# Last pair of ternary pieces turned three slots later, and eight x1 transposes moved ahead of the last maximum, in a conditioned feed-forward block

**Profiler page.** The page is one execution under the profiler, slowest core; times in us unless marked ns, Lnnn a source line. Parts: engine busy times, 40 slices in busy tenths (PEclk is TensorE's granted clock), DMA queues, the critical chain, the costliest instruction groups (busy, mean ns, idle before and its releaser), DMA issues.

```text
span 948.3 us, 13789 instructions
## 1 busy us (share of the span) xinstructions
PE 937.0 (99%) x5266; PEld 465.8 (49%) x5266; DVE 675.4 (71%) x1030; ACT 437.5 (46%) x800; POOL 53.3 (6%) x53
## 2 busy tenths in 40 slices
PE   9999989999999999999999999999999999999998
PEld 7555544444444444444444444444444444445486
DVE  5778887767877687767877687857877684256766
ACT  6898676214742166214642166213742255114343
POOL 1000000000000000000000000000000000000564
PEclk9999999999999999999999999999999999999999
DMA  8899543664446443664447543664446534320584
GB/s 286 230 223 218 166 154 98 167 170 147 120 129 177 151 136 98 167 177 144 116 131 182 141 140 101 174 172 145 111 125 181 151 91 140 103 72 29 179 309 178
DMA packets 118810, 145.36 MB, mean 153 GB/s; under 512 B 51796, under 2 KB 57432, under 8 KB 118232
## 3 DMA queue, kind: packets, MB, share of 16 engines
q1 hardware_dynamic: 118744, 144.48, 53.1%
HBM read 112.72 MB, written 20.97 MB: 141 GB/s over the span
## 4 chain that ended last, share of the span: by engine, by line
PE 93%; ACT 3%; DVE 2%; DMA 1%; issue 1%; SPq 0%; DVEq 0%; ACTq 0%
PE bank L1081 22%; PE bank L1082 22%; PE bank L1083 22%; PE bank L1181 10%; PE bank L1140 6%; PE bank L1191 1%; PE bank L1323 1%; PE bank L1314 1%; PE bank L1061 1%; PE bank L1344 1%; PE bank L1346 1%; PE bank L1345 1%; DMA xn<-in_x 1%; PE bank L1353 1%; PE bank L1354 1%
## 5 line engine op out<-in xcount | busy, mean ns | idle before, releaser
L1081 PE MATMUL bank<-x_split,w_hi 128*128 128x512 f16 x1016 | 385.7, 380 | 0.0
L1082 PE MATMUL bank<-x_split,w_hi 128*128 128x512 f16 x1016 | 385.6, 380 | 0.0
L1083 PE MATMUL bank<-x_split,w_lo 128*128 128x512 f16 x1016 | 385.4, 379 | 0.0
L822 DVE STREAM_TRANSPOSE delta_reg<-delta_reg 128x512 f32<-128x512 f32 x256 | 262.5, 1108 | 54.2 <-DMA delta_reg<-in_L_cond_Wdu 20.2
L636 ACT ACTIVATE g<-h 128x512 f32<-128x512 f32 x128 | 80.6, 630 | 309.6 <-DVE h L918 309.6
L1083 PEld LDWEIGHTS bank<-x_split,w_lo 128*128 128x128 f16 x1016 | 99.5, 98 | 120.2 <-issue 0.6
L1081 PEld LDWEIGHTS bank<-x_split,w_hi 128*128 128x128 f16 x1016 | 99.6, 98 | 119.6 <-issue 7.1
L1082 PEld LDWEIGHTS bank<-x_split,w_hi 128*128 128x128 f16 x1016 | 99.5, 98 | 113.5 <-issue 0.5
L918 DVE SCALAR_TENSOR_TENSOR h<-bank,desc,g 128x512 f32<-128x512 f32 x128 | 93.2, 728 | 83.6 <-issue 57.4
L620 ACT ACTIVATE g<-bank,desc 128x512 f32<-128x512 f32 x128 | 87.5, 684 | 115.5 <-PE bank L1083 115.2
L1181 PE MATMUL bank<-wqT,qreg 128*128 128x512 fp8e4 x448 | 101.3, 379 | 0.0
(11 more groups left out here) (175 smaller groups left out, 631.3 us busy)
## 6 DMA issues: line engine op xcount, KB each, us to landing
delta_reg<-in_L_cond_Wdd SPq DMA_DIRECT2D x128, 256.0 KB, 2.9
delta_reg<-in_L_cond_Wdu SPq DMA_DIRECT2D x128, 256.0 KB, 2.9
qreg<-in_L_cond_up_w SPq DMA_DIRECT2D x32, 256.0 KB, 4.7
xr<-in_x SPq DMA_DIRECT2D x30, 256.0 KB, 3.7
x_scratch<-xr SPq DMA_DIRECT2D x30, 256.0 KB, 3.2
xn<-in_x SPq DMA_DIRECT2D x7, 1024.0 KB, 5.9
h<-in_L_cond_down_w SPq DMA_DIRECT2D x4, 1024.0 KB, 7.7
delta_reg<-in_L_cond_down_w SPq DMA_DIRECT2D x8, 512.0 KB, 4.7
```

What stands on the lines that cost most here:

```text
L822: dve.transpose(natT[:, t, k, :, :].rearrange("p a (r e) -> p e a r", e=4), nat[:, v % HALVES, :]).then_inc(nat_turned, 1)
L1081: pe.matmul(bank[:, :], w_hi[:, k, cols], xh[:, par, k, :], start=(k == 0), stop=False)
L1082: pe.matmul(bank[:, :], w_hi[:, k, cols], xl[:, par, k, :], start=False, stop=False)
L1083: mm = pe.matmul(bank[:, :], w_lo[:, k, cols], xh[:, par, k, :], start=False, stop=(k == KD - 1))
```

**Timings so far.**

| what | us |
|---|---|
| median of three runs | 948.66 |
| the profiled execution's own time | 950.06 |
| its span | 948.3 |
| TensorE matmul busy | 937.0 (99%) |
| VectorE busy | 675.4 (71%) |
| ScalarE busy | 437.5 (46%) |

**Task.**

```python
# x (4, 1024, 512) f32; cond (4, 128); up_w (4096, 512); down_w (512, 2048)
scale = cond @ norm_w.T + 1.0
h = x * (scale[:, None, :] * jax.lax.rsqrt(mean(x * x) + EPS))
val, gate = jnp.split(h @ up_w.T, 2, axis=-1)
h = val * jax.nn.gelu(gate, approximate=False)
hq = act_quant(h)            # per row: round(h * 127 / max|h|), scaled back
wq = weight_quant(down_w)    # round(w / mean|w|) clipped to -1..1, scaled back
x1 = hq @ wq.T + x
# second layer, weights conditioned by batch entry
Wd_b = Wd + ((cond @ Wdd.T + bdd) * 0.1).reshape(B, BN, D)
Wu_b = Wu + ((cond @ Wdu.T + bdu) * 0.1).reshape(B, D, BN)
down = jax.nn.relu(jnp.einsum('bld,bnd->bln', x1, Wd_b) + bd)
out = x1 + jnp.einsum('bln,bdn->bld', down, Wu_b) + bu
```

**Change tried.** The last pair of pieces is transposed in slot 20 instead of 18, behind the value products of that slot, and the ScalarE copy of it moves along; the other seven pairs stay one slot behind their scaling. At the end, the x1 slices 0 and 1 of chunk 1 (eight transposes) go to the banks Y and HY instead of those of the gate and value, and stand ahead of the transposes of the last maximum instead of behind them. Between the maximum and the spreading of the scales TensorE now does slices 0 and 1 of the first down layer of chunk 0, where it did the eight transposes and slice 0.

```diff
+        def first_bank(c, k):
+            return (Y, HY)[k] if c == 1 and k < 2 else x1_bank[k]
...
-        def pairs_in(c, j, late=0):
-            return [i for i, slot in enumerate((9, 10, 11, 12, 13, 14, 15, 17)) if slot + late == FT * c + j]
+        def pairs_in(c, j):
+            return [i for i, slot in enumerate((9, 10, 11, 12, 13, 14, 15, 17)) if slot == FT * c + j]
+
+        def pairs_turned(c, j):
+            return [i for i, slot in enumerate((10, 11, 12, 13, 14, 15, 16, 20)) if slot == FT * c + j]
...
-                    for i in pairs_in(c, j, 1):
+                    for i in pairs_turned(c, j):
                         copy_pieces(i)
...
-                    act.activation(x1T[:, par, k, :], x1_bank[k][:, :], ACT.Copy).then_inc(x1T_done, 1)
+                    act.activation(x1T[:, par, k, :], first_bank(c, k)[:, :], ACT.Copy).then_inc(x1T_done, 1)
...
-                    for i in pairs_in(c, j, 1):
+                    for i in pairs_turned(c, j):
                         turn_pieces(i)
...
-                    if c == 1:
+                    if c == 1 and k < 2:
+                        pe.wait_ge((y_done, layers_ready)[k], (TT * (NCH - 1), 2 * NB - 1)[k])
+                    elif c == 1:
                         pe.wait_ge(x1T_done, k + 1)
...
-                    pe.wait_ge(x1T_done, KD * c + k + 1)
+                    pe.wait_ge(x1T_done, KD * c + max(k + 1, 2 * c))
...
             turn_x1_first(0)
+            turn_x1_first(1, (0, 1))
             turn_absrun(NCH - 1)
-            turn_x1_first(1, (0, 1))
-            down_layer_first(0, TA, (0,))
+            down_layer_first(0, TA, (0, 1))
             spread_scales(NCH - 1)
             turn_x1_first(1, (2, 3))
-            down_layer_first(0, TA, (1, 2, 3))
+            down_layer_first(0, TA, (2, 3))
             down_layer_first(1, HY)
```

More of the change, by code:

```diff
@@ L1306, in turn_x1_first @@
                     for t in range(TT):
-                        mm = pe.transpose(x1_bank[k][:, t * P:(t + 1) * P], x1_buf[c][:, t, k * P:(k + 1) * P], identf[:, :])
+                        mm = pe.transpose(first_bank(c, k)[:, t * P:(t + 1) * P], x1_buf[c][:, t, k * P:(k + 1) * P], identf[:, :])
                     mm.then_inc(x1_turned, 1)
```

**Outcome.** Run time stayed within half a per cent, down by 0.48%.

The changed kernel takes 943.98 us (median of four, 943.62 to 944.56) beside 948.72 us of the kernel before on the same chip (median of four, 947.7 to 949.74). The ratio is 0.9952, 95% interval 0.994 to 0.9964. The profiled executions' spans are 942.8 us after and 948.3 us before.

What follows compares the result with a forecast made beforehand. The prediction took TensorE to bound the kernel in both places, each part filling a wait rather than removing work. It summed 948.66 - 4.1 - 0.5 = 944.1 us, range 942.5 to 946.0.

Steps and rivals of the forecast that it cites:

- the first part: Slot 18, last pair's transposes moved two slots later: 2.85 us wait, 1.25 us slow clock, 0.2 us transposes; about 4.1 us.
- The wait: Slot 18: TensorE stands 2.85 us until VectorE has written the last pair; all of it gained.
- The clock: Behind the slot 18 wait: granted clock 0.52 over 2.60 us loses 1.25 us; transposes at the lower clock, estimated 0.2 us.
- VectorE's lateness: Slots 20 and 21: late VectorE might stop TensorE instead; judged to fit narrowly, 0.2 us allowed for small waits.
- both meetings: Value of slot 20 (gate ends 136.8, h ready 136.2 us); second half of slot 21's batch (144.4, turning ends 144.3).
- This allowance of 0.2 us: Slots 20 and 21: 0.2 us set aside for small waits of TensorE on VectorE.
- The strongest way to the other side: Value of slot 20 or batch of slot 21: TensorE stops, clock falls, later maximum costs 0.5 us; 949.2 us; slower: chance 0.02.
- The second part: End of the program: eight transposes, about 0.9 us, fill the 0.55 us idle before the last maximum; about 0.5 us gained.

Runs made afterwards that it cites:

- the second part alone: Against the kernel after: the last pair transposed in slot 18 as before, the end of the program as changed; 947.47 us, ratio 0.9992.

**Why the prediction was right.**

**The main cause is the first part, 4.30 us.** Before, TensorE stood still in slot 18 until VectorE had written the last pair of pieces, and then, in the profiled execution, ran at a lower clock. With the pair transposed in slot 20 and nothing else changed, the stretch from VectorE's `h` of slot 17 to the last product of slot 127 is 732.73 us instead of 737.03, exactly as in the whole change. Of the 4.30 us, 2.72 are the standing still and 1.58 the lower clock. The prediction gave this part about 4.1 us.

**The wait.** The prediction took the idle time of the profile's row, 2.85 us. From where the next matmul would have started (the last one started at 128.74 us, and they follow each other every 0.216 us, so 128.96) to the first transpose (131.97) it is 3.01 us. The row's figure is smaller because it starts where the modelled end of the last matmul is, 0.16 us later.

**The clock.** The prediction took 1.25 us for the slow stretch behind the wait and an estimate of 0.2 us for the transposes. With the wait as long as before but filled with 13 matmuls that nothing reads, the granted clock stayed at 1.00 and 1.58 us came back, though no wait was shortened. The matmuls behind the wait show it in the kernel before, and so does the granted clock (the column ahead of the last two):

```profile
132.80 0.63 PE L1081 MATMUL bank<-x_split,w_hi 128*128 128x512 f16 x1
...
135.27 0.38 PE L1081 MATMUL bank<-x_split,w_hi 128*128 128x512 f16 x1
...
132.70:134.90 2.20, 2.20 (x8) 0.86 (x7) 2.20 (x4) 2.12 (x4) 0.00 (x0) 0.50 0.00 0
```

Six of them take 135.27 - 132.80 = 2.47 us where 6 x 0.216 = 1.30 would do, so 1.17 us; the transposes held TensorE for 0.83 us (131.97 to 132.80) instead of 0.45 (138.80 to 139.25), so 0.38 us more rather than 0.2. Together 1.55 us, against 1.58 measured. In 132.7 to 134.9 us the granted clock is 0.50, the lower of its two levels (1.2 of 2.4 GHz). The Trainium skill, TensorE: Matmul & The Clock Gate, section "What's actually happening", has the throttled level as the default, which activity releases; the trace of the filled wait agrees, as activity alone kept the clock at 1.00.

What the prediction had too strong is that the clock falls each time. It read this from one profiled execution. The mean granted clock of 10 of 23 runs of the kernel before is 0.998, as in the profiled one, and that of the other 13 is 0.999 or 1.000, as in all 27 runs without the standing still. So it very probably fell in the 10 only. Against the 13, transposing the pair in slot 20 gains 2.7 us by the medians, which is the 2.72 us of the standing still; the 1.58 us come on top in the 10.

**VectorE's lateness.** The prediction asked whether TensorE, now free to run on, would meet VectorE, found that both meetings fit narrowly, and allowed 0.2 us. The value of slot 20 did not wait. The batch of slot 21 did: its second half started only when VectorE had turned the last unit, and the batch took 4.02 us instead of 3.66. The prediction had rounded TensorE's times up step by step and put the batch at 142.6 us, 14.11 us behind the start of VectorE's `h` of slot 17 (128.96 + 60 x 0.216 + 0.45 for the transposes would have been 142.37 us); it came 13.87 us behind it. VectorE had its unit at 15.91 us behind that start, where 15.79 was taken. The margin had been 0.1 us. This allowance of 0.2 us was the step that came out too small, by 0.16 us; as the wait and the transposes were taken too low as well, the sum was hardly touched: 3.01 + 1.55 - 0.36 = 4.20 us, beside 4.30 measured; where the last 0.10 us lie is not shown. The strongest way to the other side, in which the clock falls again at these meetings and all is lost, did not come: the stretch from 135 to 145 us was busy 9.85 of 10.00 us at a clock of 1.00. That the pair went two slots further was not needed for this; with one slot further the same stretch came to 732.79 us.

**The second part: forecast 0.5 us, measured 0.77.** The prediction priced the wait ahead of the last maximum at its idle time, 0.55 us, less a little. The term was mis-sized: from the last product to the first of the last down products TensorE needed 12.22 us, and 11.45 with the wait filled. The idle time is again less than the wait costs. The sixteen transposes ahead of the wait take 1.75 us from their start to the next instruction when nothing waits (861.00 to 862.75 us after), so before, TensorE could have gone on at 865.73 + 1.75 = 867.48 us; it did at 868.20, 0.72 us later. The four transposes of the maximum then took 0.49 us to the next instruction instead of 0.44. Together that is 0.77 us. The Trainium skill, Perfetto Trace Analysis, section "Identifying the Most-Contended Engine", holds the busy share of the matmuls for a poor measure of how close a kernel is to its limit, as they are pipelined; the 0.77 us lost for 0.55 us of idle time point the same way. That the maximum comes later was indeed borne by what follows: its transposes now start 2.83 us behind the last product instead of 2.68 (0.2 to 0.3 us later was forecast, 0.15 measured), and from the last down products to the end both traces have 70.56 us. What the prediction left unsaid is that the eight transposes had themselves filled the time between the maximum and the scales, which VectorE works out from it. The gain needs the slice of the first down layer that takes their place: with that slice put back behind the scales, TensorE waited 0.55 us there and the stretch was 12.21 us again.

**The sum.** 4.1 + 0.5 = 4.6 us were forecast, 944.1 us; the traces have 4.30 + 0.77 = 5.07 us, and the medians are 948.72 - 943.98 = 4.7 us apart. That the forecast came within 0.2 us is in part luck. Its terms for the wait, the clock and the second part were all too low, while it counted the clock in full, which only 10 of the 23 later runs of the kernel before seem to pay. Against these 23 runs of the kernel before (948.26 us) the gain is 4.3 us; 2.72 + 0.77 us and 10/23 of 1.58 us give 4.2. The two parts act in stretches 720 us apart and add up: alone they gave the same 4.30 and 0.76 us.

**What to carry to other kernels.**

- Where one engine sets the time, a single wait of it is priced at two terms: the time from where its next instruction would have started, and the slow matmuls behind the wait where the granted clock falls. Here they were 3.01 + 1.55 us for a wait listed as 2.85 us, and 0.77 us, with no fall of the clock, for one listed as 0.55 us.
- Before an instruction is moved out of the way, write down when the engine will now arrive at its next two or three waits; an engine that no longer waits in one place comes early to the next, and the slow producer is still as late there. And before work is moved into a wait, ask which wait it was filling where it stood.
- A gain of a tenth of a per cent is read from marks in the trace on both sides of the change, not from the times alone, when the start of the executions scatters by more. And before a cost seen in one profile is counted in full, look at the granted clock of every run: here the profile showed a fall that, by their mean clock, 13 of 23 runs did not have.

**What the runs showed of the hardware that was not expected.**

- The same wait does not seem to lower the clock in every execution. The mean granted clock of the kernel before is 0.998 in 10 of 23 runs (median 948.60 us) and 0.999 or 1.000 in 13 (947.57 us); with only the end of the program changed it is 0.998 in 7 of 10.
- Where the clock falls by the wait, it is not at a fixed place behind it. After 2.85 us of standing still in the kernel before, the transposes at 131.97 us already ran slow, and the products were fast again from 135.27 us. After 2.89 us in the kernel with only its end changed, the transposes at 130.10 us and three products ran at full speed, and nine slower ones followed, from 131.21 to 134.53 us. The cost was nearly the same: the stretch was 737.03 us in one and 737.16 in the other.
- The loading at the start varies between executions of code that is the same there: VectorE's product `h` of slot 17 started at 126.62 to 128.49 us in seven profiles. In the profile of the second part alone, that made the span 945.7 us, 2.6 us less than the kernel before, of which only 0.77 us are the change's.
